# A graph network on one core: SyncE's row fetch in the layer of maxima, and the last layer's dense part lot by lot

### What is the reference?

```python
# layer of maxima (EDGE)
feat = concatenate([x[dst], x[src] - x[dst]], axis=-1)
msg = feat @ W.T + b
out = segment_max(msg, dst, num_segments=n)
x = layernorm(x + where(isfinite(out), out, 0.0))
# attention (GAT)
Wh = x @ W
score = Wh[row] @ a_src + Wh[col] @ a_dst
edge_e = exp(-leaky_relu(score, 0.2))
h = segment_sum(edge_e[:, None] * Wh[col], row) / segment_sum(edge_e, row)[:, None]
x = layernorm(x + elu(h))
```

### Which lines change?

SyncE also fetches one set of every eighth chunk in the layer of maxima, from a list of its own. The stores of max_rows and the loads of the scan's operand are issued by ScalarE instead of SyncE, a store right behind the copy of its own chunk. After the layer, the last layer's root, norm (now on ScalarE, in place in X), turn, product and copies run for each lot of 7 blocks (groups of 2, 2, 2 and 1), with one store of wh_rows a lot; VectorE's memset and separate sum tile go, and the indices of lot m + 2 are given out after the first addition of lot m. Rows of wh_rows now hold the column of ones first. The lot loops are unrolled.

```diff
-HELPED = (SAGE1, SAGE2, GIN, GAT)
+HELPED = (SAGE1, SAGE2, GIN, EDGE, GAT)
...
-            def load_starts(a, c):
-                sp.dma_start(starts_b[:, a, :], starts_dram.rearrange("(c e) -> c e", e=CHUNK)
-                             [ds(c, 1), :].rearrange("o e -> (o e)").partition_broadcast(P)
-                             ).then_inc(starts_here[a], 16)
-            def store_max(r, c):
-                for h in range(HALVES):
-                    at = r * J + h * Q
-                    sp.dma_start(max_rows.rearrange("(c h p q) f -> c h p q f", h=HALVES, p=P, q=Q)[ds(c, 1), h, :, :, :]
-                                 .rearrange("o p q f -> p (o q) f"),
-                                 ring[:, at:at + Q, 0:D]).then_inc(row_stored[r], 16)
-            def edge_chunk(c, lap, r, first=False, refill=True):
-                announce(EDGE, r, lap)
+            def edge_chunk(c, m, i, slot=None, refill=True, more=True):
+                lap, r = 2 * m + i // RING, i % RING
+                helped = slot is not None
+                if helped and i == PAIR - 1:
+                    sp.wait_ge(S["helped"], 16 * P * m + 16 * P * (HELPED.index(EDGE) * PAIRS + 1))
+                    settle(sp)
+                announce(EDGE, r, lap, pair=(m, i // RING) if helped else None)
                 if refill:
                     stage_idx(EDGE, r, c + RING)
-                if not first or r >= 1:
-                    sp.wait_ge(S["scanned"], c)
+                if not helped:
+                    return
+                if i == 0:
+                    sp.wait_ge(S["help_here"], 16 * m + 16 * (HELPED.index(EDGE) * PAIRS + 1))
                     settle(sp)
-                if refill or r < RING - 1:
-                    load_starts((r + 1) % 2, c + 1)
-                if not first or r >= 2:
-                    sp.wait_ge(S["back_copied"], c - 1)
-                    settle(sp)
-                    store_max((r - 2) % RING, c - 2)
-            sp.wait_ge(S["hot_free"], 1)
-            load_starts(0, 0)
+                if i < len(HELP_BATCHES):
+                    help_rows(EDGE, m, slot, sum(HELP_BATCHES[:i]), HELP_BATCHES[i])
+                if i == len(HELP_BATCHES) - 1 and more:
+                    stage_help(EDGE, m + 1)
+            stage_help(EDGE, 0)
+            for c in range(2 * PAIR):
+                edge_chunk(c, c // PAIR, c % PAIR, slot=c // PAIR)
+            with sp.Fori(1, PAIRS // 2 - 1) as n:
+                for i in range(2 * PAIR):
+                    edge_chunk(n * (2 * PAIR) + i, 2 * n + i // PAIR, i % PAIR, slot=i // PAIR)
+            for c in range((PAIRS - 2) * PAIR, PAIRS * PAIR):
+                edge_chunk(c, c // PAIR, c % PAIR, slot=c // PAIR % 2, more=c // PAIR < PAIRS - 1)
             for r in range(RING):
-                edge_chunk(r, 0, r, first=True)
-            with sp.Fori(1, LAPS - 1) as lap:
-                for r in range(RING):
-                    edge_chunk(lap * RING + r, lap, r)
-            for r in range(RING):
-                edge_chunk(CHUNKS - RING + r, LAPS - 1, r, refill=False)
-            for c in (CHUNKS - 2, CHUNKS - 1):
-                sp.wait_ge(S["back_copied"], c + 1)
-                store_max(c % RING, c)
+                edge_chunk(CHUNKS - RING + r, PAIRS, r, refill=False)
             for r in range(RING):
                 sp.wait_ge(row_stored[r], 16 * HALVES * LAPS)
...
             def rows_turn(c, r):
                 pe.wait_ge(S["chunks_here"], c + (EDGE * CHUNKS + 1))
                 for j in range(J):
+                    place = r * J + j
+                    if j == J - 1 and c % PAIR == PAIR - 1:
+                        place = HELP_SLOT + c // PAIR % 2
                     last = turn(ps[:, 2 * (r % 2) + j // Q, :].rearrange("f (p q) -> f q p", q=Q)[:, j % Q, :],
-                                ring[:, r * J + j, 0:D])
+                                ring[:, place, 0:D])
                 last.then_inc(S["rows_turned"], 1)
...
+            def turn_gat(g, blocks):
+                pe.wait_ge(fed["gat"], g + 1)
+                for i, b in enumerate(blocks):
+                    last = turn(bank(TURN_BANK, g % 2)[:, i * P:(i + 1) * P], X[:, b, :])
+                last.then_inc(turned["gat"], 1)
+            def mix_gat(g, blocks):
                 pe.wait_ge(copied["gat"], g + 1)
-                for i in range(G):
-                    last = mm(bank(MIX_BANK, half)[:, i * W:i * W + D + 2], turned_b[:, half, i, :], w_gat[:, :])
+                for i in range(len(blocks)):
+                    last = mm(bank(MIX_BANK, g % 2)[:, i * W:i * W + D + 2], turned_b[:, g % 2, i, :], w_gat[:, :])
                 last.then_inc(mixed["gat"], 1)
...
-            dense("gat", turn_nodes("gat"), mix_gat)
+            for m in range(LOTS):
+                prev = None
+                for g, blocks in groups_of(m):
+                    turn_gat(g, blocks)
+                    if prev:
+                        mix_gat(*prev)
+                    prev = g, blocks
+                mix_gat(*prev)
...
+            def load_starts(a, c):
+                act.dma_start(starts_b[:, a, :], starts_dram.rearrange("(c e) -> c e", e=CHUNK)
+                              [ds(c, 1), :].rearrange("o e -> (o e)").partition_broadcast(P)
+                              ).then_inc(starts_here[a], 16)
+            def store_max(c, r):
+                act.wait_ge(S["back_copied"], c + 1)
+                settle(act)
+                for h in range(HALVES):
+                    at = r * J + h * Q
+                    act.dma_start(max_rows.rearrange("(c h p q) f -> c h p q f", h=HALVES, p=P, q=Q)[ds(c, 1), h, :, :, :]
+                                  .rearrange("o p q f -> p (o q) f"),
+                                  ring[:, at:at + Q, 0:D]).then_inc(row_stored[r], 16)
...
-            def back_lap(lap):
+            def back_lap(lap, last=False):
                 for r in range(RING):
                     back_copy(lap * RING + r, r)
+                    if not last or r < RING - 2:
+                        load_starts(r % 2, lap * RING + (r + 2))
                     if r % 2 == 0:
                         x2_block(lap * (RING // 2) + r // 2)
+                    store_max(lap * RING + r, r)
             act.wait_ge(S["z_stats_out"], 1)
+            act.wait_ge(S["hot_free"], 1)
+            for a in range(2):
+                load_starts(a, a)
             back_lap(0)
-            with act.Fori(1, LAPS) as lap:
+            with act.Fori(1, LAPS - 1) as lap:
                 back_lap(lap)
-            root()
-            def use_gat(g, half):
+            back_lap(LAPS - 1, last=True)
+            def norm_gat(g, blocks):
+                for b in blocks:
+                    last = nc.scalar.activation(X[:, b, :], X[:, b, :], ACT.Identity, bias=mv[:, b, 1:2],
+                                                scale=rstd[:, b:b + 1])
+                last.then_inc(fed["gat"], 1)
+            def copy_gat(g, blocks):
+                n = len(blocks)
+                act.wait_ge(turned["gat"], g + 1)
+                nc.scalar.copy(turned_b[:, g % 2, 0:n, :].rearrange("p q n -> p (q n)"),
+                               ps[:, TURN_BANK + g % 2, 0:n * P]).then_inc(copied["gat"], 1)
+            def use_gat(g, blocks):
+                n, at = len(blocks), slice(blocks[0], blocks[0] + len(blocks))
                 act.wait_ge(mixed["gat"], g + 1)
-                frm = ps[:, MIX_BANK + half, :].rearrange("p (i f) -> p i f", i=G)
-                nc.scalar.copy(inv[:, ds(g * G, G)], frm[:, :, D]).then_inc(used["gat"], 1)
-                chain.up(nc.scalar.copy(acc_wh[:, ds(g * G, G), 0:D], frm[:, :, 0:D]))
-                chain.link(nc.scalar.copy(acc_wh[:, ds(g * G, G), D + 1:D + 2], frm[:, :, D + 1:D + 2]))
-                store_group("gat", wh_rows, acc_wh[:, ds(g * G, G), :], g)
-            looped_dense(copy_turned("gat", G), use_gat, 2)
+                frm = ps[:, MIX_BANK + g % 2, :].rearrange("p (i f) -> p i f", i=G)
+                nc.scalar.copy(inv[:, at], frm[:, 0:n, D + 1])
+                nc.scalar.copy(acc_wh[:, at, 1:D + 2], frm[:, 0:n, 0:D + 1]).then_inc(used["gat"], 1)
+            for m in range(LOTS):
+                lot = slice(m * LOT, (m + 1) * LOT)
+                root(rstd[:, lot])
+                act.wait_ge(S["lot_scales"], m + 1)
+                if m == 0:
+                    act.wait_ge(S["wh_ones"], 1)
+                todo = groups_of(m)
+                for i in range(len(todo) + 2):
+                    if i < len(todo):
+                        norm_gat(*todo[i])
+                    if 1 <= i <= len(todo):
+                        copy_gat(*todo[i - 1])
+                    if i >= 2:
+                        use_gat(*todo[i - 2])
+                act.wait_ge(used["gat"], todo[-1][0] + 1)
+                act.dma_start(wh_rows[m * LOT * P:(m + 1) * LOT * P, :].rearrange("(b p) f -> p b f", p=P),
```

(171 more changed lines are left out.)

### What does the profiler show before the change?

The page is one execution under the profiler, slowest core; times in us unless marked ns, Lnnn a source line. Parts: engine busy times, 40 slices in busy tenths (PEclk is TensorE's granted clock), DMA queues, the critical chain, the costliest instruction groups (busy, mean ns, idle before and its releaser), DMA issues.

```text
span 10180.4 us, 162961 instructions
## 1 busy us (share of the span) xinstructions
PE 5159.9 (51%) x25833; PEld 4737.6 (47%) x25834; DVE 4116.5 (40%) x6764; ACT 1689.6 (17%) x4546; POOL 7397.5 (73%) x7825
## 2 busy tenths in 40 slices
PE   4444566644445665444455553333333156656666
PEld 4444455544444554444444443333333145555555
DVE  4555522322222443222223332222222566666777
ACT  0111111100000110000000121111111034434455
POOL 7777777777777776777777637777777557777776
PEclk7776677666667777666677756666565566666666
DMA  4222222222222222222222125555555242222232
GB/s 97 55 55 55 58 65 65 58 54 54 54 54 56 65 65 54 54 54 54 54 55 55 47 76 134 131 133 131 133 131 133 70 64 55 55 55 55 55 66 61
DMA packets 840202, 732.06 MB, mean 72 GB/s; under 512 B 398892, under 2 KB 688683, under 8 KB 839243
## 3 DMA queue, kind: packets, MB, share of 16 engines
q0 software_dynamic: 250176, 514.44, 20.8%
q1 hardware_dynamic: 509568, 168.25, 7.2%
q10 hardware_dynamic: 79794, 42.71, 1.4%
HBM read 587.72 MB, written 137.01 MB: 71 GB/s over the span
## 4 chain that ended last, share of the span: by engine, by line
POOL 40%; issue 25%; SPq 15%; DMA 7%; DVE 4%; PE 4%; POOLq 2%; ACT 1%; DVEq 1%; ACTq 0%
POOL ring L558 40%; SPq L398 10%; PE ps L628 4%; DMA ring<-z_rows,idx_ring 4%; SPq L394 2%; POOLq L578 2%; DVE onehot L1216 1%; DVE work L1277 1%; SPq L485 1%; SPq L370 1%; SPq L366 1%; DMA ring<-x_rows,idx_ring 1%; SPq L478 1%; DMA ring<-h_rows,idx_ring 1%; DMA ring<-in_x,idx_ring 0%
## 5 line engine op out<-in xcount | busy, mean ns | idle before, releaser
L628 PE MATMUL ps<-ring,onehot 128*128 x18880 | 3711.1, 379 | 3269.3 <-SPq L381 2659.0
L628 PEld LDWEIGHTS ps<-ring,onehot 128*128 128x128 f32 x18880 | 3494.7, 287 | 3462.9 <-issue 3462.5
L558 POOL DMA_INDIRECT ring<-z_rows,idx_ring x1564 | 1475.5, 943 | 661.6 <-issue 475.5
L558 POOL DMA_INDIRECT ring<-wh_rows,idx_ring x1539 | 1453.4, 944 | 580.6 <-issue 454.0
L558 POOL DMA_INDIRECT ring<-x_rows,idx_ring x1539 | 1451.8, 943 | 489.9 <-issue 464.2
L558 POOL DMA_INDIRECT ring<-h_rows,idx_ring x1539 | 1452.1, 944 | 486.2 <-issue 462.6
L558 POOL DMA_INDIRECT ring<-in_x,idx_ring x1539 | 1458.5, 948 | 470.6 <-issue 463.2
L1216 DVE SCALAR_TENSOR_TENSOR onehot<-key,first_node,ps 128x1024 f32<-128x1024 f32 x1180 | 1509.2, 1279 | 690.9 <-issue 666.7
L1228 DVE TENSOR_TENSOR acc<-acc,ps 128x129 f32 x1178 | 337.6, 287 | 3133.0 <-PE ps L628 3076.4
L1677 DVE TENSOR_TENSOR_SCAN work<-onehot,work,ps 128x1024 f32<-128x1024 bf16 x195 | 457.7, 2347 | 1447.0 <-PE ps L631 1447.0
L631 PE MATMUL ps<-ident,ring 128*128 128x128 f32 x1568 | 385.9, 428 | 1200.8 <-SPq L381 1200.8
(11 more groups left out here) (181 smaller groups left out, 3347.7 us busy)
## 6 DMA issues: line engine op xcount, KB each, us to landing
max_rows<-ring SPq DMA_DIRECT2D x392, 256.0 KB, 3.9
onehot<-starts_dram SPq DMA_DIRECT2D x196, 256.0 KB, 3.7
ring<-in_x SPq DMA_DIRECT2D x3072, 0.5 KB
ring<-h_rows SPq DMA_DIRECT2D x3072, 0.5 KB
ring<-x_rows SPq DMA_DIRECT2D x3072, 0.5 KB
ring<-wh_rows SPq DMA_DIRECT2D x3072, 0.5 KB
ring<-z_rows,idx_ring POOLq DMA_INDIRECT x1564
ring<-in_x,idx_ring POOLq DMA_INDIRECT x1539
```

The source lines that it names most:

```text
L558: pool.indirect_dma_start(ring[:, r * J + j, 0:cols], None, table[q], bass.IndirectOffsetOnAxis(idx_ring[:, r, j:j + 1], 0)).then_inc(gath ...
L628: return nc.tensor.matmul(o, lhsT, rhs, start=start, stop=stop)
```

### How long did it take before?

| what | us |
|---|---|
| time, median of 3 | 10201.47 |
| profiled execution: its time, its span | 10182.15, 10180.4 |
| GpSimd busy, VectorE, TensorE, ScalarE | 7397.5, 4116.5, 5159.9, 1689.6 |
| layer of maxima: first gather, last gather | 5995.9, 7946.8 |
| in it, GpSimd's waits for stores of max_rows | 0.9 |
| window 6100 to 7900: ScalarE busy, DMA engines' share | 216.98, 0.51 |
| GpSimd's wait for the stores of wh_rows, from the last pick on | 94.3 |
| first gather of the last layer | 8200.4 |

### What was predicted before the run?

The prediction took the layer of maxima to be bound by GpSimd's row gathers, 1.25 us apiece. Layer 30, lots 8 and dense part 69 sum to 107 us off 10201.5, giving 10094 us, range 10075 to 10125.

### What happened to the run time?

New time over old: 0.988, so faster.

The changed kernel takes 10075.93 us (median of three runs, 10075.38 to 10081.74) against 10201.47: 125.5 us less, a ratio of 0.988 with a 95% interval of 0.9862 to 0.9897. Its profiled execution has a span of 10074.2 us. Measured once more beside the kernel before on another occasion, it took 10060.56 against 10184.74 us, 124.2 less, ratio 0.9877 (0.986 to 0.9893).

What follows compares the result with a forecast made beforehand.

Steps and rivals of the forecast that it cites:

- The dense part: Behind the last lot: norm, turn, product and store hide under the next lots, 78 us shrink to 9, 69 us less.
- The layer of maxima: In that layer: 24 of GpSimd's 1,564 gathers go to SyncE at 1.25 us each, 30 us less.
- The way to a slower kernel: Layer of maxima: SyncE announces chunks late, GpSimd waits 6 us a pair, 144 us, 10240 us; slower by over 0.2%: 0.02.
- The pace of the lots: Behind the layer: memset gone and indices earlier, a lot takes 9.9 us instead of 10.5, 13 x 0.6 = 8 us less.

Runs made afterwards that it cites:

- late indices: The changed kernel with the indices of lot m + 2 given out after the statistics of lot m, as before: 10069.09 us, 8.5 over the changed kernel.

### Why was the prediction right, and where it was short?

**Main cause, as forecast.** The time is lower because the last layer's norm, turn and product no longer stand alone behind the picks. From the last pick to the last layer's first gather GpSimd stood for 95.2 us, and now stands for 24.1: 71.1 of the 120.6 us by which the traced executions of the two kernels differ. Of the rest, 29.6 come from the layer of maxima and 18.8 from faster picks. In times: with the changes to the layer alone the kernel took 10151.0 us, with the whole change 10060.6, so picks and dense part together are worth 90.4 of the 124.2 us measured side by side. That the 71.1 us are the overlap and not a cheaper form is shown by the same instructions held back until the picks were over: 10154.6 us, that stretch 118.9 us instead of 24.1.

**The dense part: 69 us forecast, 71.1 measured.** The step was that 78 us shrink to the some 9 of the last lot. Exposed now are 6.7 us from the last lot's root to the issue of its store. The forecast gave ScalarE 8 to 9 us a lot, just hidden under the next lot's picks; it needs less: 7.3 us from root to root with the dense part held back, 7.7 us in the changed kernel where it goes on to the next lot after an idle 0.46 us (roots at 8033.44, 8041.11 and 8048.78), against the 8.75 us of seven picks.

**The layer of maxima: 30 us forecast, 29.6 measured.** The step was 24 gathers at 1.25 us with nothing else moved. The layer's first to last gather went from 1950.9 to 1921.3 us, and changed alone it gave 29.5. SyncE's bursts of 20 fetches take 8.1 us each, but GpSimd waited for stores of max_rows in no gap longer than 0.3 us, an ordinary issue gap. The way to a slower kernel that the prediction named (6 us of waits in every eight chunks, 10240 us) did not occur.

**The pace of the lots: mis-sized.** The prediction put a lot at 9.9 us instead of 10.5 and this term at 8 us; the picks went from 143.6 to 124.8 us, 18.8 less (to 122.1 in the other trace of the changed kernel), and a lot's first addition came every 9.1 us on average. Over the 8.75 us of seven undisturbed picks the prediction left 1.15 us a lot of the former 1.7; the trace shows 0.4. This was the error: for the memset that goes and the indices that come earlier it took off 0.6 us a lot, where the trace shows 1.3. The time for which picks of GpSimd were held by VectorE's work fell from 12.9 to 3.8 us, waits for indices from 9.6 us to none, about half of the gain each. Putting back the memset alone made the picks 9.5 us longer, late indices alone 5.6, both 15.0. The remaining 3.8 us to the old pace go with other differences in VectorE's lot (with both put back GpSimd waited 3.7 us for indices, not 9.6), and were not tried one by one. All these are single traces, and the two of the changed kernel differ by 2.7 us.

**What held the picks.** Where no memset stands ahead of it, a pick that starts 0.18 to 0.89 us into the addition of two tiles of SBUF (1.10 us long) was held in all 21 cases of four traces, and ended 0.8 us after the addition: one at 7961.51 in the changed kernel's second trace takes 1.30 us instead of 0.94. Of 47 picks that start between 0.9 us ahead of the addition and 0.03 us into it none was held, and one that starts in its last 0.14 us ends more than 0.8 us after it in any case. The Trainium skill, SBUF — State Buffer, section Who interferes with whom, says that a VectorE instruction with two SBUF inputs contends with a GpSimd instruction that reads SBUF. The trace agrees for these picks, whose indices lie in SBUF. The operations with an input in PSUM that follow the addition held none; in the same trace the predicated copy, 1.15 us long, does not hold a pick that starts 0.24 us into it (at 7945.28), while the addition holds one that starts 0.19 us into it (at 7979.58). Each line gives start, duration, engine, source line, operation, and what it writes and reads:

```profile
7945.04 1.15 DVE L1611 COPY_PREDICATED X<-onehot,ps 128x896 f32<-128x896 int32 x1
7945.28 0.94 POOL L582 DMA_INDIRECT ring<-max_rows,pick_idx  x1 [0.30 <-issue]
...
7979.39 1.10 DVE L1605 TENSOR_TENSOR ps<-ring,Y 128x896 f32<-128x896 f32 x1 [1.91 <-DMA ring<-max_rows,pick_idx]
...
7979.58 1.71 POOL L582 DMA_INDIRECT ring<-max_rows,pick_idx  x1 [0.30 <-issue]
```

**The sum.** Forecast 30 + 8 + 69 = 107 us, 10094; the three stretches, layer, picks and what follows them, give 29.6 + 18.8 + 71.1 = 119.5, and the two traced executions, of before and of the changed kernel's second trace, differ by 120.6 (10180.4 against 10059.8). So the forecast was 12 us short, 10.8 of them in the lots and 2.1 in the dense part. The medians differ by 124 to 125 us; the 4 or 5 us beyond the traces can't be put to a stretch, since a trace is one execution. The time of 10075.9 us lies at the very edge of the stated 10075 to 10125; a median 1 us lower would have fallen outside. With a gain of 125.5 us where 107 were forecast, that it stayed inside is luck.

### What carries over to other kernels?

A serial dense part of 78 us between two GpSimd-bound stretches is worth hiding even in a form that is dearer by itself (103 us exposed): only the last lot's share remains. When an operation of VectorE beside GpSimd's gathers goes away, count not its own 0.8 us but the gathers that it holds, and look at their durations (here up to 2.5 us among many of 0.94 us). Before two traces are subtracted, compare a stretch that nothing changed: 2 or 3 ns more on each of 7,696 gathers go with a first trace of the changed kernel 14 us longer than the second (10074.2 against 10059.8 us).

### What did the runs show that was not expected?

A memset holds GpSimd's picks too. In the changed kernel (second trace) a pick that starts 0.64 us ahead of the addition is not touched by it, and one that starts within it is:

```profile
7960.26 0.94 POOL L582 DMA_INDIRECT ring<-max_rows,pick_idx  x1 [0.30 <-issue]
...
7960.90 1.10 DVE L1605 TENSOR_TENSOR ps<-ring,Y 128x896 f32<-128x896 f32 x1 [2.77 <-DMA ring<-max_rows,pick_idx]
...
7961.51 1.30 POOL L582 DMA_INDIRECT ring<-max_rows,pick_idx  x1 [0.30 <-issue]
```

With the memset put back ahead of the addition, a pick that also starts 0.64 us ahead of the addition, but 0.08 us into the memset, takes 2.51 us. It is not the only one: in the four traces with a memset all 23 picks that start within it and ahead of the addition are held until 0.8 us after the addition (and one more that starts 0.12 us ahead of the memset), where in the four traces without it 41 picks start less than 0.9 us ahead of the addition and all take 0.94 or 0.95 us. What counts is what VectorE is doing when the pick starts. The same section of the Trainium skill (SBUF — State Buffer, Who interferes with whom) says that an instruction with at most one SBUF input, outside VectorE's two-port modes, does not contend with GpSimd; whether this memset, which has no input at all, ran in such a mode no trace here shows. The measurement decides: it held the picks.

How often a pick is held depends on where the picks of one lot land in the rhythm of the next one's: 8 were held in the second trace of the changed kernel, none when the dense part was held back, and 3 in the first trace of the changed kernel, whose picks took 122.1 us where those of the second took 124.8.
